# Retention heads of a decoder kernel: the squares on another engine, and a new order of four engines' work inside a step

## The diff under test

- VectorE: the shuffle of tile +2 comes before the normalisation of tile +3.
- The squares of a head are made by ScalarE, from PSUM, behind its copy of the heads; VectorE keeps their sum.
- TensorE: the late tile's heads are turned ahead of the scores, and tile +3 is turned ahead of the output product.
- In the two cross attention steps that finish the last two retention tiles, ScalarE copies the turned heads before its exponential, TensorE makes the output product before the value projection, which then waits until that product has been added to x, and VectorE adds it to x behind its first maximum instead of at the end.

```diff
--- before.py
+++ after.py
@@ -171,10 +171,10 @@
 SOME = {"v_norm": TWO_NORMS, "base_sb": SOFTMAX, "swapped": ROTARY,
         "zmax_sb": (ATT0,), "zero_exp": (ATT0,), "pad_mask": (XATT0,), "pad_in": (XATT0,), "gn_var": (RET,),
         "gn_eps": (RET,), "gn_rstd": (RET,), "nm_sb": SOFTMAX, "m_out": SOFTMAX, "inj_sb": SOFTMAX,
-        "o_sb": (RET,), "rotated": ROTARY}
+        "rotated": ROTARY}
 PER_TILE = {"s_out": (2, 2, 2, 0, 2), "s_max": (2, 2, 2, 0, 2), "st_out": (2,) * 5, "probs": (2,) * 5, "pv_out": (2,) * 5,
             "dve_ln": (1, 1, 1, 1, 1), "dve_nm": (4, 1, 1, 0, 1),
-            "dve_o": (2, 1, 1, 1, 1), "pool_r": (2, 1, 2, 1, 1), "pool_m": (0, 2, 0, 2, 0)}
+            "o_sb": (0, 0, 0, 2, 0), "dve_o": (2, 1, 1, 0, 1), "pool_r": (2, 1, 2, 1, 1), "pool_m": (0, 2, 0, 2, 0)}
 
 
 N_PER_TILE = {"lg_out": (0, 1, 1), "lg_sb": (0, 1, 1), "n_base": (2, 1, 1), "n_sq": (0, 1, 0)}
@@ -1105,23 +1105,25 @@
                 if keys:
                     last.then_inc(S["qk_out"], 1)
 
-            def project_values(tile):
+            def project_values(tile, late=None):
                 w = w_of[tile.l % 2][:, W_QKV:W_O].rearrange("p (c n) -> p c n", c=KC)
                 src = ctxT[:, tile.q] if tile.l in CROSS else hT[:, tile.p]
                 last = tile.back(1)
                 wait(pe, "va_sb", last)
                 if tile.l == RET and isinstance(tile.t, int) and tile.t == 0:
                     pe.wait_ge(S["centred"], 1)
-                if tile.back(3) is not None:
+                if late:
+                    wait(pe, "x_done", late)
+                elif tile.back(3) is not None:
                     wait(pe, "x_done", tile.back(4) if tile.back(3).l == RET else tile.back(3))
                 for c in range(KC):
                     last = mm(ps[:, B_V, 0:D], src[:, c, :], w[:, c, 2 * D:3 * D], start=(c == 0), stop=(c == KC - 1))
                 last.then_inc(S["v_out"], 1)
 
-            def out_project(tile, at):
+            def out_project(tile, last_values):
                 w = w_of[tile.l % 2][:, W_O:W_COLS].rearrange("p (c n) -> p c n", c=KC)
                 wait(pe, "oT_sb", tile)
-                wait(pe, "va_sb", at[1] if 1 in at else last_of(tile))
+                wait(pe, "va_sb", last_values)
                 wait(pe, "x_done", tile.back(1))
                 for c in range(KC):
                     last = mm(output(tile), oT[:, tile.p, c, :], w[:, c, :], start=(c == 0), stop=(c == KC - 1))
@@ -1231,16 +1233,16 @@
                 if out:
                     turn_sums(out)
                 to_max = at[1] if 1 in at and at[1].l != RET else None
+                if late:
+                    turn_out(late, at)
                 if now and now.l == RET:
                     scores(by_key(now, 0) + by_key(now, 1))
-                    if late:
-                        turn_out(late, at)
                     if 1 in at:
                         project_values(at[1])
-                    if late:
-                        out_project(late, at)
                     if 3 in at:
                         turn_in(at[3], at)
+                    if late:
+                        out_project(late, at[1])
                     if to_max:
                         scores(by_query(to_max, 0))
                     weigh_values(now, 0)
@@ -1250,20 +1252,18 @@
                     return
                 scores((by_query(to_max, 0) if to_max else []) + (by_key(now, 0) if now else []))
                 if late:
-                    turn_out(late, at)
+                    out_project(late, now)
                 if done:
                     turn_out(done, at)
                 if 1 in at:
-                    project_values(at[1])
+                    project_values(at[1], late)
                 first_units(normed(at))
                 turn_normed(normed(at), at)
                 scores((by_query(to_max, 1) if to_max else []) + (by_key(now, 1) if now else []))
                 if 3 in at:
                     turn_in(at[3], at)
-                if late:
-                    out_project(late, at)
                 if done:
-                    out_project(done, at)
+                    out_project(done, at[1] if 1 in at else last_of(done))
                 logits(normed(at))
                 if now:
                     weigh_values(now, 0)
@@ -1624,8 +1624,11 @@
                 if tile.l == RET:
                     wait(act, "sum_out", tile)
                     wait(act, "oT_out", tile.back(2))
-                    copy(o[:, tile.p].rearrange("p (h d) -> p h d", h=H),
-                         ps[:, B_O, 0:H * VW].rearrange("p (h d) -> p h d", h=H)[:, :, 0:HD]).then_inc(S["o_sb"], 1)
+                    src = ps[:, B_O, 0:H * VW].rearrange("p (h d) -> p h d", h=H)[:, :, 0:HD]
+                    copy(o[:, tile.p].rearrange("p (h d) -> p h d", h=H), src).then_inc(S["o_sb"], 1)
+                    if tile.back(1).l == RET:
+                        wait(act, "gn_var", tile.back(1))
+                    nc.scalar.activation(gsq.rearrange("p (h d) -> p h d", h=H), src, ACT.Square).then_inc(S["o_sb"], 1)
 
             def weighed(tile):
                 wait(act, "pv_out", tile)
@@ -1688,10 +1691,10 @@
                     queries_keys(at[2])
                 if out:
                     attended(out)
+                if late and late.l == RET:
+                    turn_out(late)
                 if now:
                     exp(now, 0)
-                if late and late.l == RET:
-                    turn_out(late)
                 if out and out.l != RET:
                     turn_out(out)
                 if 1 in at:
@@ -2082,7 +2085,6 @@
 
                 if tile.l == RET:
                     wait(dve, "o_sb", tile)
-                    link(tt(gsq, o[:, p], o[:, p], ALU.mult), 1)
                     nc.vector.tensor_reduce(gn[:, p, 0], gsq.rearrange("p (h d) -> p h d", h=H), AX.X,
                                             ALU.add).then_inc(S["gn_var"], 1)
                     return
@@ -2166,10 +2168,10 @@
                 combine_next(at)
                 if late:
                     head_norm(late)
+                if 2 in at:
+                    swap(at[2])
                 if 3 in at:
                     normalise(at[3])
-                if 2 in at:
-                    swap(at[2])
                 if out:
                     attended(out)
                 if 1 in at:
@@ -2220,6 +2222,8 @@
                     swap(at[2])
                 if to_max:
                     maxima(to_max, 0)
+                if late:
+                    residual(late)
                 if 3 in at:
                     second_norm(at[3])
                 if 1 in at:
@@ -2233,8 +2237,6 @@
                 if to_max:
                     maxima(to_max, 1)
                     split_maxima(to_max)
-                if late:
-                    residual(late)
                 if out and out.l != RET:
                     residual(out)
                 zero_keys(to_max)
```

## The computation

```python
x = x + _L1_attn_ref(_layernorm(x, axis=-1), L1_attn_WQ, L1_attn_WK, L1_attn_WV, L1_attn_WO, L1_attn_gamma, L1_attn_beta)
x = x + _L1_xattn_ref(_layernorm(x, axis=-1), ctx_1024, ctx_1024, ...)
...
# _L1_attn_ref
Q = jnp.einsum('bsd,hud->bshu', x, WQ)
K = jnp.einsum('bsd,hud->bshu', x, WK)
V = jnp.einsum('bsd,hud->bshu', x, WV)
Q = xpos_rotate(Q)
K = xpos_rotate(K)
QK = jnp.einsum('bihd,bjhd->bhij', Q, K)
QKD = QK * D[None]          # D: the decay mask of each head
R = jnp.einsum('bhij,bjhd->bihd', QKD, V).reshape(b, s, d)
R = group_norm(R, gamma, beta, h)   # each head: subtract the mean, divide by the root of the variance
y = R @ WO
```

## The kernel as it stood

| what | before |
|---|---|
| median of 3 runs | 1390.39 us |
| the profiled execution's own time | 1386.85 us, its span 1384.7 us |
| TensorE busy, of the span | 1248.2 us (90%) |
| VectorE / ScalarE / GpSimd busy | 952.5 / 674.6 / 662.2 us |
| 921 to 1051 us, about the 16 retention steps: TensorE / VectorE / ScalarE / GpSimd busy of 130 us | 116.85 / 107.23 / 59.24 / 97.82 us |
| 1051 to 1072 us, the first two cross attention steps: TensorE / VectorE busy of 21 us | 17.32 / 12.69 us |

### One profiled run, no edit

How to read it: one execution, slowest core, us unless ns; L and a number is a source line. 1 busy time by engine, 2 the same in 40 slices (tenths; PEclk the granted TensorE clock), 3 DMA queues, 4 the chain that set the end, 5 groups by cost and what they waited for, 6 DMA issues and landing times.

```text
span 1384.7 us, 36083 instructions
## 1 busy us (share of the span) xinstructions
PE 1248.2 (90%) x13299; PEld 1059.6 (77%) x13299; DVE 952.5 (69%) x2136; ACT 674.6 (49%) x1385; POOL 662.2 (48%) x867
## 2 busy tenths in 40 slices
PE   5999979989999999989899999959998999938997
PEld 4777759977777788767799999947776888727886
DVE  3887843347887777746777777659975678783347
ACT  2555655424444555653377777624543455523331
POOL 4455541036555355530346655238783444427536
PEclk9999999979999999999999999989999999968999
DMA  6000000020000000000456866241000000027954
GB/s 243 3 2 0 2 31 1 1 95 18 13 15 2 6 18 11 17 17 1 158 191 236 293 229 223 76 144 33 0 17 9 25 31 25 17 83 269 403 186 147
DMA packets 45954, 113.94 MB, mean 82 GB/s; under 512 B 7165, under 2 KB 29886, under 8 KB 41568
## 3 DMA queue, kind: packets, MB, share of 16 engines
q1 hardware_dynamic: 30848, 85.47, 17.5%
q0 software_dynamic: 8208, 20.60, 4.5%
q10 hardware_dynamic: 6768, 6.16, 1.3%
HBM read 95.55 MB, written 18.74 MB: 83 GB/s over the span
## 4 chain that ended last, share of the span: by engine, by line
PE 58%; DVE 21%; issue 9%; POOL 7%; ACT 2%; DMA 2%; DVEq 0%; POOLq 0%; SPq 0%; ACTq 0%
PE ps L1185 24%; PE ps L1103 8%; DVE negmax L1986 7%; PE ps L1147 4%; PE ps L1127 3%; PE ps L1048 3%; PE ps L1488 2%; PE ps L1051 2%; PE ps L1154 2%; PE ps L989 2%; DVE u L1963 1%; POOL gn L954 1%; PE ps L1036 1%; PE ps L1064 1%; POOL rstd L831 1%
## 5 line engine op out<-in xcount | busy, mean ns | idle before, releaser
L1554 ACT ACTIVATE probsT_all<-ps 128x1024 f32<-128x1024 f32 x128 | 131.1, 1024 | 159.6 <-PE ps L1051 159.6
L1986 DVE TENSOR_REDUCE negmax<-ps 128x8 f32<-128x1024 f32 x128 | 155.7, 1217 | 58.8 <-PE ps L1048 58.5
L1051 PE MATMUL ps<-qe,kf 32*128 32x256 f32 x1280 | 149.6, 379 | 0.0
L1048 PE MATMUL ps<-kf,qe 32*128 32x128 f32 x2048 | 146.2, 281 | 0.0
L1048 PEld LDWEIGHTS ps<-kf,qe 32*128 32x128 f32 x2048 | 127.8, 187 | 1.7 <-issue 0.8
L1051 PEld LDWEIGHTS ps<-qe,kf 32*128 32x128 f32 x1280 | 108.5, 185 | 3.4 <-issue 2.5
L826 POOL TENSOR_SCALAR eps_sum<-mv 128x1 f32<-128x1 f32 x80 | 18.8, 235 | 173.4 <-DVE mv L1934 116.9
L1103 PE MATMUL ps<-hT,w_even 128*128 128x128 f32 x640 | 89.1, 286 | 3.6 <-ACT hT L1547 3.5
L916 POOL TENSOR_TENSOR fT_lo<-act_sb,fT_hi 128x256 fp32r<-128x256 f32 (+1 forms) x48 | 35.4, 738 | 117.0 <-ACT fT_hi L1546 116.6
L1147 PE MATMUL ps<-probsT_all,va 128*32 128x128 f32 x2560 | 87.5, 276 | 3.8 <-DVE probsT_all L1979 3.4
L757 POOL DMA_INDIRECT back_of<-be,to_u x46 | 46.9, 1018 | 92.1 <-ACT be L1546 82.0
(11 more groups left out here) (325 smaller groups left out, 4031.5 us busy)
## 6 DMA issues: line engine op xcount, KB each, us to landing
w_tile<-in_w_f SPq DMA_DIRECT2D x15, 1536.0 KB, 7.3
w_tile<-in_w_f SPq DMA_DIRECT2D x47, 385.0 KB, 6.8
y_back<-in_w_f SPq DMA_DIRECT2D x8, 1536.0 KB
back_of<-w_odd ACTq DMA_DIRECT2D x47, 128.0 KB
ctxT<-in_ctxT SPq DMA_DIRECT2D x32, 128.0 KB, 2.0
rows_of<-nv SPq DMA_DIRECT2D x32, 128.0 KB, 1.7
w_even<-in_w_att SPq DMA_DIRECT2D x3, 1024.0 KB, 7.3
y_back<-back_of SPq DMA_DIRECT2D x6, 512.0 KB, 5.0
```

The costliest lines, as they stand in the source:

```text
L1048: done[name, half] = mm(ps[:, bank, at:at + P], a[strip(j), c, i], b[strip(j), c], start=first, stop=first or c == KC - 1 and i == 1)
L1051: done[name, half] = mm(ps[:, bank, c * D:(c + 1) * D], a[strip(j), c], b[strip(j), c].rearrange("p i k -> p (i k)"), start=first, stop=fi ...
L1554: nc.scalar.activation(half_of(probsT_all, half), ps[:, 2:4].rearrange("p b n -> p (b n)"), ACT.Exp, scale=HD ** -0.5).then_inc(S["probs"], 1)
L1986: nc.vector.tensor_reduce(m, ps[:, 0:2].rearrange("p b (h k) -> p (b h) k", h=HB), AX.X, ALU.max, negate=True).then_inc(S["s_max"], 1)
```

## Measured

New time over old: 0.9961, so close to no change.

The changed kernel took 1383.84 us (median of 5 runs, 1383.62 to 1387.34), the kernel before 1390.47 us beside it (median of 5, 1388.06 to 1394.06). The ratio is 0.9961, with a 95% interval of 0.9947 to 0.9975.

A forecast was written before the change was run, and what follows sets the result against it. The prediction took TensorE as the retention stage's tightest engine, with GpSimd's and VectorE's loops also having to shorten. Saving 4 us in retention plus 2 us at the handover, 6 us, gave 1384.4 us, between 1379 and 1389.

The forecast's parts named there:

- the 14 steps: Retention steps with a late tile: each about 0.3 us shorter, 14 x 0.3 = about 4 us saved.
- the turn of the rows: Retention step on TensorE: turning the next rows, about 0.31 us, fills the 0.52 us gap before the output product.
- the squares' move: Retention step: VectorE loses a 0.41 us square; ScalarE gains one of about 0.38 us and has the room.
- The strongest way to the other side: Handover value projection stalls TensorE about 1 us per step, GpSimd's retention chain keeps its length: 1392 us; slower given 0.05.

## Looking back

### Why the prediction was right, and where its sum was not

The kernel became faster, by about 0.4%: 1383.84 us against 1390.47 us, and in a second comparison 1385.65 us against 1389.85 us. The prediction was 1384.4 us, between 1379 and 1389. The direction and the places were right; the sum behind it was not right in its parts. The sum was 6 us, 4 in the retention steps and 2 at the handover, and the stretch where both lie became 3.2 us shorter. That the time came out within 0.6 us of the forecast is luck.

**The main cause.** In the stretch from the filled retention pipeline to the first full cross attention step, the changed kernel takes 3.2 us less (133.3 us instead of 136.5 us, the same in two profiles of each kernel). Half of it is 12 retention steps, most of them of 7.42 instead of 7.58 us (89.55 instead of 91.14 us together), and half the last retention step with the two cross attention steps that finish the last retention tiles (35.53 instead of 37.12 us together). The medians differ by 4.2 us in one comparison and 6.6 us in the other. The 3.2 us, 0.23%, lie inside the interval of the comparison with 4.2 us (0.17% to 0.49%) and just outside that of the one with 6.6 us (0.25% to 0.53%). Where the other 1 to 3.4 us come from was not shown; the start of the stage alone lies between 910.1 and 914.9 us in eight profiles, with the same work ahead of it.

**TensorE's gap and the second loop.** The prediction said that TensorE had one real gap in a retention step, 0.52 us before the output product, that it waits there for the copy of the values and not for the turned heads that the row names, and that turning the next rows first fills it, as long as the loop through GpSimd shortens too. That held. With only TensorE's order put back the step was 7.58 us again and the gap 0.52 us. With only the shuffle put back behind the normalisation the step was 7.64 us, with TensorE's new order in place: the root of the rows, the normalisation, the shuffle, the two rotations and the root of the heads followed each other without slack, and in the kernel before this loop was 7.58 us long. Two loops of equal length bounded the step, and with either edit alone the usual step stays at 7.58 us or above. The prediction also had GpSimd's wait of 1.22 us for the shuffle shrink. It hardly did (1.12 us): the shuffle now waits for the copy of queries and keys, 0.72 us in the step shown, in place of the normalisation.

**The size of the step was wrong.** The prediction put it at about 7.3 us and the 14 steps at 4 us. It is 7.42 us, and 12 steps give 1.6 us. The term that failed is the turn of the rows, taken as some 0.3 us saved in each step. (Its 0.31 us is the time to the start of the next products, at 989.69; the row of the turn itself says 0.38.) The turn did leave its old place: from the output product to the weighted values it is 1.03 us instead of 1.25. But it did not fit into the gap whole: the gap shrank from 0.52 to 0.30 us, where the prediction had about 0.2 us stay, and from the value projection to the output product it is 1.65 us instead of 1.55. The value projection, now straight behind the scores, takes 1.13 instead of 1.03 us, and so the copy of the values comes about 0.1 us later. The stretch from the sums to the values is 0.05 us shorter. In the two steps compared this nets 0.17 us, and 0.16 us in the usual step.

**The squares were wrong in kind.** The prediction took the squares' move as 0.41 us off VectorE, which has the room. With everything else changed and the squares back on VectorE the kernel took 1401.94 us, 1.0104 times the kernel before, and the step 8.49 us. The square took 1.31 us instead of 0.41, since the earlier shuffle lets GpSimd's rotation start 0.13 us ahead of it. The kernel before shows the same where its square falls behind a multiplication of GpSimd: two of its 16 took 1.09 us, and they too ended 0.28 us after that multiplication. So the move is not a small saving beside the shuffle: in this order of VectorE's work it is its condition, and without it the change costs 14 us against the kernel before instead of helping. A square on VectorE ahead of the normalisation was not tried.

**The handover.** The prediction put the two cross attention steps at 2 us saved. It is 1.5 us, and 1.6 us with the last retention step. The second step is 2.15 us shorter, the waits for the late copy (1.55 us) and the late sum (1.00 us) having gone against a new wait of 0.53 us. The first is 0.67 us longer: a wait of 1.14 us for VectorE's first maximum is gone, but the value projection waits 0.75 us for the late sum, the turn of the heads 0.25 us and the weighted values 0.18 us; the rest was not traced. With the old handover put back the second step was 13.52 us again instead of 11.37, and the kernel took 1387.28 us against 1385.65, a difference that is not clear of noise by itself.

The strongest way to the other side was a value projection that stalls TensorE for about 1 us in each handover step, and a GpSimd loop that keeps its old length. The stalls came, at 0.75 and 0.53 us. The loop did shorten; with the shuffle put back it kept its length (7.63 us), and the kernel took 1390.32 us, 1.0007 times the kernel before.

### What to carry to other kernels

When a step repeats at one length, close every loop through it, link by link, before pricing an edit: two loops of the same 7.58 us stood here, and with either edit alone the step did not get shorter. When an edit moves one engine's start, look up what else runs beside it in the timeline, since an instruction of VectorE that took 0.41 us just ahead of a GpSimd instruction took 1.31 us just behind it. A gap is worth less than its length: of the 0.31 us of work moved into one, 0.16 us came back.

### What was not expected of the hardware

- The same VectorE instruction (128 x 256, both inputs in SBUF) took 0.41 us when it began 0.19 us ahead of GpSimd's rotation, and 1.31 us when it began 0.13 us behind it. Behind another multiplication of GpSimd, by 0.23 us, it took 1.09 us. In both cases it ended 0.28 us after the GpSimd instruction.
- GpSimd's inverse root of the heads, 2.91 us for 128 x 16, does not hold up VectorE in this way: the additions of queries and keys, which also read SBUF twice, take 0.42 us beside it. But it took 3.07 us itself where it began 0.12 us after such an addition.
- The granted clock fell at the handover in two of eight profiles (to 0.65 and 0.50 in two windows of the one, 0.66 in one of the other), right behind the same 1.2 us of idle time that the changed kernel passed at 1.00.
